# Graph network with attention on one core: one SBUF operand for VectorE's comparisons, nine of 16 groups staged, later index gathers, bias added on VectorE

### What does this kernel compute?

```python
h = (x @ W).reshape(n, HEADS, OUT_DIM)
a_src = jnp.einsum('nhc,hc->nh', h, att_src)
a_dst = jnp.einsum('nhc,hc->nh', h, att_dst)
e = jax.nn.leaky_relu(a_src[src] + a_dst[dst], NEG_SLOPE)
m = jax.ops.segment_max(e, dst, num_segments=n)
e = jnp.exp(e - m[dst])
denom = jax.ops.segment_sum(e, dst, num_segments=n)
alpha = e / (denom[dst] + 1e-16)
out = jax.ops.segment_sum(h[src] * alpha[:, :, None], dst, num_segments=n)
out = out.reshape(n, HEADS * OUT_DIM) + bias      # then layer norm, residual, layer norm
```

### What was edited?

- The bias of the projection is no longer a TensorE matmul of one row. VectorE adds it while it takes the product out of PSUM; it also copies the attention columns. ScalarE did both copies before.
- The constant numbers 0 to 255 against which the scan's index rows are compared are copied into PSUM bank 7, so each comparison reads one operand from SBUF and one from PSUM.
- In the merge the sums rotate over four PSUM banks instead of eight. The four banks left hold the counter 0 to 127 for the edge-to-node comparisons and the weights of the odd groups, which ScalarE copies there once the weights exist (`spread_weights`). The odd groups' scalings then read their weights from PSUM; the even ones still read both inputs from SBUF.
- With four banks, the own terms of the nodes are weighed into banks only from node tile 8 on; tiles 4 to 7 begin with a bank of zeros, and tiles 0 to 7 still get their own term later.
- Place 8 is staged too: 58 groups staged instead of 52, 46 direct.
- GpSimd's two gathers for the scan rows' first values stand behind the first four staged groups, and the gathers of the nodes' maxima behind the direct groups of places 6 to 15.

```diff
--- before.py
+++ after.py
@@ -50,10 +50,11 @@
 TURNS = EDGE_TILES // UNROLL
 QUADS = EDGE_TILES // GROUP
 PLACES = 16
-SUM_BANKS = 8
+SUM_BANKS = 4
+OWN_LATER = 8
 STEPS_A_LOAD = 20
 LOADS = 2
-STAGED_PLACES = tuple(range(1, PLACES, 2))
+STAGED_PLACES = tuple(sorted((*range(1, PLACES, 2), PLACES // 2)))
 STAGED_QUADS = [q for q in range(QUADS) if q % PLACES in STAGED_PLACES]
 DIRECT_QUADS = [q for q in range(QUADS) if q % PLACES not in STAGED_PLACES]
 THIRDS = 4
@@ -1732,11 +1733,11 @@
                 i, ps, freed = bank()
                 for k in range(K_IN):
                     m = T(lambda e, ps=ps, j=j, k=k: e.matmul(ps[:, 0:DIM + 2 * HEADS], xT[:, k, j * P:(j + 1) * P],
-                                                              w3[:, k, :], start=(k == 0), stop=False),
+                                                              w3[:, k, :], start=(k == 0), stop=(k == K_IN - 1)),
                           freed, turned_ok[j])
-                m = T(lambda e, ps=ps: e.matmul(ps[:, 0:DIM], ones[0:1, :], brow[0:1, B_ATT, :], start=False, stop=True), biases)
-                A(lambda e, ps=ps, j=j: e.copy(h_rows[:, j, :, 0:HEAD_DIM], heads(ps[:, 0:DIM])), m, ones_ok)
-                reader[i] = cp = A(lambda e, ps=ps, j=j: e.copy(
+                V(lambda e, ps=ps, j=j: e.tensor_tensor(h_rows[:, j, :, 0:HEAD_DIM], heads(ps[:, 0:DIM]), heads(brow[:, B_ATT, :]),
+                                                        ALU.add), m, biases, ones_ok)
+                reader[i] = cp = V(lambda e, ps=ps, j=j: e.tensor_copy(
                     a_both[:, :, j, :], ps[:, DIM:DIM + 2 * HEADS].rearrange("p (r h) -> p r h", h=HEADS)))
             kept_both[g] = cp
             projected[0] = m
@@ -1860,20 +1861,21 @@
                 gather_group(e, quad, place[quad % PLACES], s_place[quad % PLACES])
 
         def gather_rows(e):
-            e.wait_ge(*w_pair)
-            e.wait_ge(*row_first_known)
-            for c in range(2):
-                e.indirect_dma_start(out=first_value[:, c:c + 1], out_offset=None, in_=t_pair,
-                                     in_offset=bass.IndirectOffsetOnAxis(ap=row_first[:, c:c + 1], axis=0)).then_inc(s_first_value, 16)
             e.wait_ge(*w_h)
             for n in range(STAGED):
                 d = n % DIRECT
                 if n >= DIRECT:
                     e.wait_ge(s_kept_rows[d], 16 * (n // DIRECT))
                 gather_group(e, STAGED_QUADS[n], staging[d], s_staged[d])
+                if n == 3:
+                    e.wait_ge(*w_pair)
+                    e.wait_ge(*row_first_known)
+                    for c in range(2):
+                        e.indirect_dma_start(out=first_value[:, c:c + 1], out_offset=None, in_=t_pair,
+                                             in_offset=bass.IndirectOffsetOnAxis(ap=row_first[:, c:c + 1], axis=0)).then_inc(s_first_value, 16)
             gather_direct(e, [q for q in DIRECT_QUADS if q < 2 * IN_CHAIN])
+            gather_direct(e, [q for q in DIRECT_QUADS if 2 * IN_CHAIN <= q < PLACES])
             gather_last(e)
-            gather_direct(e, [q for q in DIRECT_QUADS if 2 * IN_CHAIN <= q < PLACES])
             weigh_own(e)
             gather_direct(e, [q for q in DIRECT_QUADS if q >= PLACES])
 
@@ -1903,6 +1905,8 @@
         for q in range(TERMS):
             table_ok = V(lambda e, q=q: e.tensor_copy(table[:, q, :, :].rearrange("p c (j h) -> p c j h", h=HEADS),
                                                       am[:, :, q, :].rearrange("p (j c) h -> p c j h", c=2)), t)
+        picked_value = psum[7][:, :].bitcast(BF16).rearrange("p (c n) -> p c n", c=2)
+        picked_ok = V(lambda e: e.tensor_copy(psum[7][:, :], src_lo_hot[:, :, :].rearrange("p k n -> p (k n)").bitcast(F32)), reader[7])
         s_pair = pr.sem("node_values_written")
         w_pair = pr.dma("sp", s_pair, t_pair.rearrange("(t p c) o -> p t (c o)", p=P, c=PAIR), node_pair, scored[0])
         s_first_value = pr.sem("scan_row_values_landed")
@@ -2007,8 +2011,10 @@
                 e.wait_ge(s_low[i % ROWS_KEPT], 16 * (i // ROWS_KEPT + 1))
                 if i >= 2:
                     e.wait_ge(s_first, i - 1)
+                else:
+                    e.wait_ge(*picked_ok)
                 for c in range(2):
-                    hot = e.tensor_tensor(low_hot[i % 2][c][:, 0:n], low_row[i % ROWS_KEPT][:, 0:n], low_value[:, c, 0:n], ALU.is_equal)
+                    hot = e.tensor_tensor(low_hot[i % 2][c][:, 0:n], picked_value[:, c, 0:n], low_row[i % ROWS_KEPT][:, 0:n], ALU.is_equal)
                 hot.then_inc(s_hots, 1)
 
             pr.queue["dve"].append(dve)
@@ -2135,6 +2141,20 @@
                                                                ident[:, :]), cut_copied.get(b - 2))
             cut_copied[b] = A(lambda e, pm=pm, lo=lo, n=n: e.copy(of_cut(max_all, lo, n), turned_cut(pm, n)), m)
         weights_made, max_ok = exp_made[CUTS - 1], cut_copied[CUTS - 1]
+        TURN = GROUP * HEADS
+        odd_weights = banks[:, SUM_BANKS * COLS:SUM_BANKS * COLS + QUADS // 2 * TURN].rearrange("p (q n) -> p q n", n=TURN)
+        counted_up = banks[:, SUM_BANKS * COLS + QUADS // 2 * TURN:][:, 0:P]
+        s_spread = pr.sem("weights_beside_sums")
+
+        def spread_weights(e):
+            of_quads = p_all.rearrange("p (q n) -> p q n", n=TURN)
+            e.wait_ge(*weights_made)
+            e.wait_ge(*max_ok)
+            e.copy(counted_up, iota[:, :])
+            for lo in (3 * COLS // TURN, 0, COLS // TURN, 2 * COLS // TURN):
+                hi = min(lo + COLS // TURN, QUADS // 2)
+                e.copy(odd_weights[:, lo:hi, :], of_quads[:, 2 * lo + 1:2 * hi:2, :]).then_inc(s_spread, 1)
+
         s_run = pr.sem("segment_max_written")
         w_run = pr.dma("act", s_run, t_run[0:P * EDGE_TILES, :].rearrange("(p t) h -> p (t h)", p=P), max_all[:, 0:EDGE_TILES * HEADS], max_ok)
 
@@ -2178,16 +2198,19 @@
 
         def scale_rows(e, quad, at, turned):
             by, n = 16 if at in STAGED_PLACES else 16 * GROUP, GROUP * HEADS
+            if isinstance(quad, int) and quad in (1, PLACES - 1):
+                e.wait_ge(s_spread, 2 if quad == 1 else 4)
             e.wait_ge(s_place[at], turned * by + by)
             rows3 = place[at].rearrange("p k (h c) -> p (k h) c", c=HEAD_ROW)
-            p = p_all[:, bass.ds(quad * n, n)]
+            p = banks[:, bass.ds(turned * (PLACES // 2 * n) + (SUM_BANKS * COLS + at // 2 * n), n)] if at % 2 else \
+                p_all[:, bass.ds(quad * n, n)]
             e.tensor_tensor(rows3, rows3, p.unsqueeze(2).broadcast_to([P, n, HEAD_ROW]), ALU.mult)
 
         def node_hots(e, quad, at):
             lo = at % 2 * GROUP
             if not (isinstance(quad, int) and quad < 2):
                 e.wait_ge(s_mm, quad * GROUP + (mm0 - GROUP))
-            e.tensor_tensor(onehot[:, lo:lo + GROUP, :], iota[:, :].unsqueeze(1).broadcast_to([P, GROUP, P]),
+            e.tensor_tensor(onehot[:, lo:lo + GROUP, :], counted_up.unsqueeze(1).broadcast_to([P, GROUP, P]),
                             step_dst[:, bass.ds(quad * GROUP, GROUP)].unsqueeze(2).broadcast_to([P, GROUP, P]),
                             ALU.is_equal).then_inc(s_hot, 1)
 
@@ -2195,6 +2218,7 @@
             e.wait_ge(*weights_made)
             rounds, left = divmod(QUADS, PLACES)
             scale_rows(e, 0, 0, 0)
+            e.wait_ge(s_spread, 1)
             for at in range(PLACES):
                 node_hots(e, at, at)
                 scale_rows(e, at + 1, (at + 1) % PLACES, (at + 1) // PLACES)
@@ -2228,12 +2252,11 @@
                     e.matmul(banks[:, bass.ds(bank_at, ATT_ROW)], onehot[:, k % UNROLL, :], wide_rows[:, bass.ds(row_at, ATT_ROW)],
                              start=False, stop=False, skip_group_check=True).then_inc(s_mm, 1)
 
+        no_sums = zeros_b[:, 0:1].broadcast_to([P, ATT_ROW])
+
         def merge_act(e):
             ends_of_node = [e.alloc_register(f"node_end{k}") for k in range(NODE_TILES)]
             e.load(ends_of_node, merge_control[0:1, MERGE_STEPS:MERGE_STEPS + NODE_TILES])
-            e.wait_ge(s_own_gap, 1)
-            e.activation(p_self, own_gap, ACT.Exp).then_inc(s_self, 1)
-            e.wait_ge(s_self, 1)
 
             def weigh(to, d, signal):
                 for h in range(HEADS):
@@ -2243,15 +2266,23 @@
 
             for d in range(NODE_TILES):
                 e.wait_ge(s_mm, e.snap(ends_of_node[d], min_val=1, max_val=MERGE_STEPS + UNROLL))
-                e.copy(first_sums[d // GROUP][:, d % GROUP, :] if d < SUM_BANKS else own[:, d, :], node_bank(d)).then_inc(s_summed, 1)
+                e.copy(first_sums[d // GROUP][:, d % GROUP, :] if d < OWN_LATER else own[:, d, :], node_bank(d)).then_inc(s_summed, 1)
                 if d + SUM_BANKS < NODE_TILES:
                     e.wait_ge(s_summed, d + 1)
-                    weigh(node_bank(d + SUM_BANKS), d + SUM_BANKS, s_begun)
-                if d < SUM_BANKS:
-                    weigh(own[:, d, :], d, s_own_scaled)
```

(13 more changed lines are left out.)

### Where does the old version spend its time?

One profiled execution on the slowest core, in us unless ns is written; L12 is line 12 of the kernel. 1 busy time (PEld: TensorE's weight loads), 2 busy tenths in 40 slices (PEclk: granted clock), 3 DMA queues, 4 the chain that ended last, 5 costly groups with the idle time before them and its releaser, 6 DMA issues.

```text
span 3036.6 us, 36289 instructions
## 1 busy us (share of the span) xinstructions
PE 2533.4 (83%) x10887; PEld 1675.6 (55%) x10888; DVE 1326.1 (44%) x3641; ACT 736.1 (24%) x1657; POOL 1023.7 (34%) x927
## 2 busy tenths in 40 slices
PE   3676789999979999999999998998977993278780
PEld 1333689447976555655565555897634452144440
DVE  7798676567860010201010003304546774255658
ACT  3566655113541000100010002663300001031102
POOL 0000047777773000000000000000468887787850
PEclk8899899999989999999999999999879996599985
DMA  7455579555437434344434441342159887466551
GB/s 250 195 206 217 185 233 284 156 156 162 132 105 190 159 127 156 130 152 129 156 130 150 130 155 47 88 130 59 38 137 299 253 250 229 126 177 180 173 161 42
DMA packets 227857, 488.35 MB, mean 161 GB/s; under 512 B 47609, under 2 KB 155438, under 8 KB 227438
## 3 DMA queue, kind: packets, MB, share of 16 engines
q1 hardware_dynamic: 129343, 290.75, 30.0%
q10 hardware_dynamic: 62319, 137.95, 14.1%
q0 software_dynamic: 36032, 57.60, 7.3%
HBM read 368.81 MB, written 117.36 MB: 160 GB/s over the span
## 4 chain that ended last, share of the span: by engine, by line
PE 58%; POOL 13%; DVE 13%; issue 6%; DMA 6%; ACT 2%; ACTq 0%; DVEq 0%; SPq 0%
PE banks L1377 27%; PE banks L908 11%; POOL features_and_rows L1841 11%; DVE features_and_rows L536 5%; PE banks L2228 4%; PE banks L1092 3%; PE banks L1107 3%; PE banks L1366 2%; PE banks L1352 2%; PE banks L554 2%; DVE pair_and_bias_rows L533 2%; DMA hidden<-table_counts 2%; POOL weights_b L1841 2%; DMA features_and_rows<-table_heads,src 1%; PE banks L1734 1%
## 5 line engine op out<-in xcount | busy, mean ns | idle before, releaser
L777 POOL DMA_INDIRECT table_dense_weights<-pair_weight,dst x416 | 409.0, 983 | 537.5 <-DVE node_of_last_rows L1002 383.5
L1377 PE MATMUL banks<-own_term,features_and_rows 128*128 128x391 f32 (+1 forms) x1664 | 551.9, 491 | 0.0
L1841 POOL DMA_INDIRECT features_and_rows<-table_heads,src x380 | 481.3, 1267 | 121.3 <-issue 106.8
L908 PE MATMUL banks<-split_rows,count_columns 128*128 128x256 f32 (+1 forms) x3750 | 487.5, 288 | 15.2 <-ACT count_columns L896 11.6
L908 PEld LDWEIGHTS banks<-split_rows,count_columns 128*128 128x128 f32 x3750 | 466.3, 193 | 19.6 <-issue 10.6
L1377 PEld LDWEIGHTS banks<-own_term,features_and_rows 128*128 128x128 f32 x1664 | 314.9, 189 | 232.5
L1415 DVE TENSOR_SCALAR features_and_rows<-banks,hop_bias 128x391 f32<-128x391 f32 (+1 forms) x24 | 15.0, 625 | 901.9 <-PE banks L1377 901.9
L2228 PE MATMUL banks<-features_and_rows,edge_to_window 128*128 x880 | 264.0, 458 | 152.1 <-DVE edge_to_window L2190 130.6
L2228 PEld LDWEIGHTS banks<-features_and_rows,edge_to_window 128*128 128x128 f32 x880 | 158.3, 210 | 257.6 <-issue 242.5
L554 PE MATMUL banks<-features_and_rows,pair_and_bias_rows 128*128 128x400 f16 x806 | 199.1, 394 | 110.5 <-DVE features_and_rows L536 53.3
L1377 PE MATMUL banks<-features_and_rows 128*128 128x391 f32 (+1 forms) x832 | 277.8, 491 | 0.0
(11 more groups left out here) (415 smaller groups left out, 2693.9 us busy)
## 6 DMA issues: line engine op xcount, KB each, us to landing
hidden<-table_counts SPq DMA_DIRECT2D x305, 160.0 KB
table_dense_weights<-weights_c ACTq DMA_DIRECT2D x26, 1600.0 KB, 5.6
own_term<-table_dense_weights SPq DMA_DIRECT2D x52, 782.0 KB, 4.3
own_term<-table_dense_weights SPq DMA_DIRECT2D x52, 780.5 KB, 4.2
features_and_rows<-table_rows_by_edge SPq DMA_DIRECT2D x52, 528.0 KB, 3.9
pair_and_bias_rows<-table_edge_rows ACTq DMA_DIRECT2D x52, 512.0 KB
weights_c<-table_edge_rows ACTq DMA_DIRECT2D x52, 512.0 KB
table_rows_by_edge<-features_and_rows SPq DMA_DIRECT2D x43, 528.0 KB, 5.4
```

The lines of the kernel that those rows point to most:

```text
L777: e.indirect_dma_start(out=self.table, out_offset=bass.IndirectOffsetOnAxis(ap=self.place[:, t:t + 1], axis=0), in_=self.values[:, t:t + 1 ...
L908: m = e.matmul(to[:, 0:wide], lhs_of(k), piece(k, h, wide), start=(k == first and h == 0), stop=False, skip_group_check=True)
L1377: m = e.matmul(psum[b][:, 0:wide], z_block(block)[:, f * P:(f + 1) * P], streamed[tile % STREAM][:, lo:lo + wide], start=False, stop=(bloc ...
L1841: e.indirect_dma_start(out=to[:, k, :], out_offset=None, in_=t_h, in_offset=bass.IndirectOffsetOnAxis(ap=src[:, t:t + 1], axis=0)).then_in ...
```

### How fast was the old version?

| | |
|---|---|
| median of 3 runs | 3037.08 us (3033.0 to 3042.88) |
| profiled execution, its own time | 3038.42 us |
| its span | 3036.6 us |
| busy TensorE, VectorE, ScalarE, GpSimd | 2533.4, 1326.1, 736.1, 1023.7 us |
| mean granted clock of TensorE | 0.918 |
| moved by DMA | 488.35 MB |
| L1841, gathers of edge rows | 380 named for one tile, 481.3 us busy |
| L2184, scaling of rows | 104, 130.5 us busy |

### What was predicted before the run?

GpSimd's row gathers were taken to bound the kernel's last part. Terms of -15, -15, -55 (perhaps 20 given back) and -22 us, against a 10 to 15 us wait, were totalled as about -97: 2940 us, between 2905 and 2985.

### What happened to the run time?

Run time went down by 3.4%.

The kernel after takes 2932.24 us (median of four runs, 2931.62 to 2936.43) against 3035.81 us of the kernel before (median of four runs; the table ahead of the change has three of them): a ratio of 0.9658, 95% interval 0.9639 to 0.9678, or 103.6 us less.

What follows compares the result with a forecast made beforehand.

Steps and rivals of the forecast that it cites:

- the pace of the gathers in the scan: Scan: staged gathers go from 1.70 to about 1.35 us each once comparisons read one PSUM operand, -55 us.
- that busy DMA engines would give 20 us of it back: Scan: transfers, at 86% of the DMA engines already, give back perhaps 20 of the 55 us gained on gathers.
- a comparison from PSUM at 0.68 us: Scan: a 512-element comparison takes about 0.68 instead of 0.42 us, so the scan stays about as long as before.
- the strongest case for a slower kernel: Scan: transfers, not VectorE, limit gathers; slower comparisons add 224 x 0.27 = 60 us, giving 3067 us; slower had chance 0.04.
- GpSimd waiting 10 to 15 us for the maxima: End of scan: GpSimd waits some 10 to 15 us for the maxima, counted against the gain.
- the ninth staged place worth nothing: Before the merge: twenty-four gathers move ahead of it, changing nothing on GpSimd in sum.
- the projection: Projection: bias matmuls (24.2 us for 50) leave TensorE, which was busy all through it, about -15 us.
- the first wait: Start of the gathers: the scan-row gather no longer stands first behind a 15.55 us wait, -15 us.
- the merge: Merge: hots and every second scaling stop hindering, 184 gathers x 0.12 = -22 us.
- TensorE as the next limit: Merge: TensorE becomes the next limit, at 259 us busy of 359.

### Why the prediction of 2940 us came out near 2932 us, and which terms were wrong

**The main cause.** GpSimd issues the gathers of the edge rows one after another, and their sum, with short waits, sets when the merge can begin. With two SBUF inputs an operation of VectorE holds a gather up; with one in PSUM it does not. Each part was set back alone in a control, which is the kernel after with a few register operations added (2934.16 us). With only the scan's 224 comparisons set back to two SBUF operands the kernel took 2986.35 us: 52 us more, while the comparison itself stayed at 0.42 us and the gathers beside it went from 1.06 to 1.38 us. Nearly the whole loss was there at the merge's first scaling (51.6 us), and the merge lasted 312 us as in the control. With the merge's operands set back the kernel took 2962.30 us: 28 us more. The page "SBUF — State Buffer" of the Trainium skill, section "Who interferes with whom", says the same: a VectorE instruction with two SBUF inputs contends with a GpSimd instruction that reads SBUF, and one with at most one SBUF input does not, outside the two-port modes. These traces agree (gathers of 1.85 us beside two-SBUF comparisons, 0.95 beside comparisons from PSUM), for the issue of gathers whose indices lie in SBUF.

**Right: the pace of the gathers in the scan.** Forecast were 1.35 us a gather with its issue, down from 1.70; the trace has 1.04 + 0.30. The 55 us forecast for them stand against the 52 us that setting the comparisons back cost.

**Wrong: that busy DMA engines would give 20 us of it back.** They became busier (93% instead of 87% of the scan), but what waited were mostly the scan's index rows, not the gathers; GpSimd waited once for a staging store, 5.8 us. The waits of VectorE for the index rows grew from 29.1 to 42.2 us, and the scan from 302 to 315 us; the scan's end is not what the merge waits for, since its first scaling is released by a gather. With the scan's comparisons alone set back, the engines were busy 87% of the scan again and these waits 28.1 us. The lines of the waits, of before and of after:

```profile
DVE features_and_rows L2011 <- DMA hidden<-table_edge_indices: 29.1, 6, 13.5
```

```profile
DVE features_and_rows L2017 <- DMA hidden<-table_edge_indices: 42.2, 7, 20.4
```

The forecast's total of 97 us is also only reached without these 20 us; with all of its terms it adds up to about 75. Measured were 104 us, and 91 on the chip of the control, where the kernel before took 3025.53 us; both lie above that sum. That 2940 came so near 2932 us is in part luck: the sum left out a term that did not arise, and other terms were off in both directions.

**Wrong: a comparison from PSUM at 0.68 us.** The forecast let the scan's comparison grow from 0.42 to 0.68 us once it read PSUM. That figure was taken from a float32 operation. The comparison of bf16 values takes 0.416 us for 512 elements and 0.282 us for 256, or 0.52 ns for each further element; the float32 operation from PSUM takes 0.684 and 0.420 us, 1.03 ns for each. The page "VectorE: DVE Perf Modes" of the Trainium skill, section "Why PSUM operands drop a tier", has a PSUM operand limit VectorE to the one-port double rate and float32 to the single rate, and the trace agrees. So the strongest case for a slower kernel, 60 us of slower comparisons, could not arise.

**Wrong: GpSimd waiting 10 to 15 us for the maxima, and the ninth staged place worth nothing.** The forecast had GpSimd wait for the segment maxima ahead of the direct groups of places 6 to 15, and counted the 24 gathers that a ninth staged place moves ahead of the merge as nothing. The two belong together. With nine places staged GpSimd has gathers to issue until the maxima are out, and its longest wait there is 5.8 us, for a staging store. With eight, and all else as in the control, it stood idle 23.3 us, and the kernel took 2947.73 us, 14 us more. The more gathers go through while the scan runs, the more of them must be staged.

**Right in mechanism, sized low: the projection.** Forecast were 15 us for the 24.2 us of bias matmuls, with TensorE busy all through the projection; it was busy 101.7 of the 117 us up to 2217 us. TensorE finished the projection 25 us earlier in the trace, at a mean granted clock of 0.85 (2100 to 2192 us) instead of 0.75 (2100 to 2217 us); what the clock adds was not separated. GpSimd, which had its own scatters to issue until 2212 us, began 15 us earlier. With the bias put back on TensorE the kernel took 2954.22 us, 20 us more; in its trace 15.5 us of the shift at the first gather belong to the edit. The line of the bias matmuls before:

```profile
L1737 PE MATMUL banks<-pair_and_bias_rows,ones 1*128 1x256 f32 x50 | 24.2, 574 | 0.0
```

**Right in the kernel as it was, less by itself: the first wait.** The gathers for the scan rows' first values no longer wait 15.6 us ahead of all others. The forecast was 15 us; the first edge gather follows 17.8 us sooner on GpSimd's scatters than before, and with GpSimd's old order alone put back the kernel took 2947.39 us, 13 us more with an uncertainty of some 10. In that run the wait is only 7.7 us: VectorE had the last node scores, which the awaited table is written from, 20.4 us before GpSimd's scatters ended, in the kernel before 10.3 us. The gathers of the maxima, now behind the direct groups of places 6 to 15, moved a stall of TensorE rather than removing it: 27.0 us at its longest in the control, 29.4 with the old order.

**Right in mechanism and nearly in size: the merge.** Forecast were 22 us and TensorE as the next limit. Setting the operands back cost 28 us by the medians, 22.9 in the merge itself by the traces. TensorE is now nearly level with GpSimd: VectorE waits 72.8 us for it and 50.8 us for rows, where it waited 20.6 and 200.7 before.

The five parts, set back one at a time (the scan's comparisons, the merge's operands, the bias, the order, the ninth place), cost 52, 28, 20, 13 and 14 us, 127 together, against 91 us between the kernel before and the control on the same chip; the last two ran on another chip, where the kernel before took 3025.87 us. So the parts do not simply add. The first wait is one case that the traces show, 7.7 us alone and 15.6 in the kernel before; combinations were not measured. The sums' rotation over four PSUM banks instead of eight stood in every run, so what it costs or gives is not known.

### What carries over to other kernels?

If GpSimd's gathers are the chain, look at what VectorE does beside them: list the operations with two SBUF tensor inputs, and move one input of the most frequent to spare PSUM, a constant first. The comparison here cost nothing more for it, neither in bf16 nor in float32 (0.69 us in the merge both ways). When gathers become faster, look for where they run dry next, and stage more of them ahead of that point. When traces are compared, check first whether they were level ahead of the change: here they differed by up to 8 us. Size a changed operand from a row of the same element type.

### What was not expected of the hardware?

- A gather's time is not spread evenly: it is 0.95 us, and what VectorE's two-SBUF operations hold up comes on top. Two comparisons in a row (0.76 us) made it 1.85 us; the single scan over 3327 elements of two SBUF tensors (7.1 us) made one gather take 6.9 us, before and after:

```profile
2510.00 7.14 DVE L2114 TENSOR_TENSOR_SCAN features_and_rows<-features_and_rows 128x3327 f32<-128x3327 f32 x1
...
2510.96 6.94 POOL L1842 DMA_INDIRECT features_and_rows<-table_heads,src  x1 [0.30 <-issue]
```

- Moving one operand to PSUM halved no rate in either type: 0.418 to 0.416 us for bf16 comparisons of 512 elements, 1.252 to 1.244 us for float32 scalings of 1056.
- At 93% busy DMA engines and 288 GB/s GpSimd's gathers were still issued every 1.25 us where VectorE did not hold them up; the plain broadcast loads of the index rows were what came late.
